# Splitting the feed-forward weights on ScalarE and VectorE instead of GpSimd, a piece per image pair, in a vision-tower kernel

## The chip, the cores and the metric

The kernel runs on one core of one Trainium2 chip. The metric is the device time of one execution in microseconds, as the median of several runs. The engines are TensorE (PE in the profile; PEld is its weight load), VectorE (DVE), ScalarE (ACT), GpSimd (POOL) and SyncE (SP), each with its own queue of instructions that runs in order; they meet at semaphores only.

## The reference, cut to what matters

Sixteen images become 36 tokens each of 256 features. Then come four blocks, each added to the running state `h`:

```python
h = tokenize(x)
h = h + attention(layernorm(h))
h = h + expert_ffn(layernorm(h))
h = h + linear_attention_block(layernorm(h))
h = h + routed_moe(layernorm(h))
```

The second, `_L0_ffn_ref`, picks one expert per image and runs it over that image's tokens:

```python
last = hidden_states[:, -1, :]
logits = gelu(last @ Wp1 + bp1) @ Wp2 + bp2
sel = argmax(softmax(logits), axis=-1)
h = gelu(einsum('bsh,bhf->bsf', hidden_states, W1[sel]) + b1[sel][:, None, :])
reasoned = einsum('bsf,bfh->bsh', h, W2[sel]) + b2[sel][:, None, :]
return hidden_states + 0.3 * (reasoned @ Wo + bo)
```

The third, `_L1_attn_ref`, ends in a feed-forward part of its own, `h = gelu(layer_norm(x) @ w1 + b1)` and `x + h @ w2 + b2`, with w1 of 256 x 1024 and w2 of 1024 x 256. The change is about when and where these last two matrices are prepared.

## The kernel before, in words

All tokens lie in SBUF with the features on the partitions (`CH` = 2 chunks of 128) and the 576 tokens along the free axis, in two halves. Where fp32 accuracy is wanted at a higher matmul rate, an operand is split: `hi` is the operand rounded to fp32r, `lo` the difference, and `exact` makes three matmuls of them. So w1 and w2 (`fw1`, `fw2` in SBUF, 128 x 2048 each) need `fw1_hi`, `fw1_lo`, `fw2_hi`, `fw2_lo` before the feed-forward part of the third block. Before the change GpSimd makes them, in four pieces of 128 x 1024: a cast (L669) and a subtraction (L671) for each, behind its split of the linear attention's weights (L655, L657). TensorE waits for all four lower pieces at L2171 (`fw_lo` at 2 * CH), ahead of the first product with them.

The work beside that split is the second block, the expert feed-forward. It goes over `PAIRS` = 8 pairs of images as a software pipeline, a loop over `p` written out for each engine by hand:

- TensorE, iteration p: `load_expert(p)` (two registers from `pick`, loaded by its queue), `rows_up(p)` (8 matmuls of L1986 and two bias matmuls of L1992), `turn_rows(p-1)` (transposes of the gelu's result, L2003), `rows_down(p-2)` (L2013 and 16 matmuls of L2017), `turn_out(p-3)` (transposes of `rr`, L2027). At p = 3 `turn_hot(1)` (L1919) follows, which brings the one-hot choice of images 8 to 15.
- ScalarE, iteration p: the copy of the result p-3 from PSUM to `rr` (L900), the gelu of pair p (L906), `second_matrix(p-1)`, which copies the second image's w2 to `w2s` (L885). At p = 2, behind these, it loads the table of exp, computes the exponentials of the expert predictor for the second half (L854), and loads the table of gelu again (L913, L915). At p = 3 it ends with `one_hot_columns(1)` (L859). `rows_up(4)` needs these columns for its bias matmuls.
- VectorE, iteration p: `first_matrix(p+1)` (copies w1 of the second image, L1320), the copy of `turn_out(p-4)` to `rT` (L1339), the copy of `turn_rows(p-1)` to `hgT` (L1346). At p = 3 `predictor_pick(1)` and `one_hot(1)` come first (L1277 to L1285). At p = 3 and 4 `residual` comes last (L1291), two instructions and a wait for the second.

PSUM bank 4 holds the result of one `rows_down`, so `rows_down(p)` waits for the copy of the result before (`f2_ready` at p). Bank 5 holds one `turn_out`, so `turn_out(p)` waits for VectorE's copy of the one before (`r_ready` at p):

```python
pe.wait_ge(S["f2_ready"], p)          # rows_down(p), p >= 1
...
pe.wait_ge(S["f2_ready"], p + 1)      # turn_out(p)
if p >= 1:
    pe.wait_ge(S["r_ready"], p)
```

Of the kernel before, what the change touches and what calls it, by code (L numbers as in the profile page):

```python
# [31 lines left out]
F32 = mybir.dt.float32  # L32
# [3 lines left out]
ALU = mybir.AluOpType  # L36
ACT = mybir.ActivationFunctionType
AX = mybir.AxisListType

IMGS, SEQ, EMB, PATCH = 16, 36, 256, 768  # L40
TOK = IMGS * SEQ
CH = EMB // 128
HALVES = 2
HT = TOK // HALVES
PAIRS = IMGS // 2
# [130 lines left out]
def tower(nc, patches, w_proj, w_kqv, cols, consts, consts2, wp1, wp2, w1x, b1x, w2x, b2x, wo,  # L176
          qkv_w, kv_b, out_w, ffn_w1, ffn_w2, route_w, moe_gu, moe_down, out):
    with ExitStack() as ctx:
        def sb(name, shape, dt=F32, where=ctx):
            return where.enter_context(nc.sbuf_tensor(name, shape, dt))  # L180
# [9 lines left out]
        ps = ctx.enter_context(nc.psum_tensor("ps", [128, 8, 512], F32))  # L190
# [64 lines left out]
        with ExitStack() as reg:  # L255

            fw1_lo = sb("fw1_lo", [128, CH, DFF], F32R, where=reg)
            fw2_lo = sb("fw2_lo", [128, DC, EMB], F32R, where=reg)
        with ExitStack() as reg:
            fw1 = sb("fw1", [128, CH, DFF], where=reg)  # L260
            fw2 = sb("fw2", [128, DC, EMB], where=reg)
# [26 lines left out]
        with ExitStack() as reg:  # L288
            w1s = sb("w1s", [128, 2, CH, FFN], where=reg)
            w2s = sb("w2s", [128, 2, FC, EMB], where=reg)  # L290
            fw1_hi = sb("fw1_hi", [128, CH, DFF], F32R, where=reg)
            fw2_hi = sb("fw2_hi", [128, DC, EMB], F32R, where=reg)
# [21 lines left out]
        rr = sb("rr", [128, 2, EMB])  # L314
# [81 lines left out]
        S = {}  # L396
# [70 lines left out]
        def value_block(t, b, o):  # L467
# [2 lines left out]
            dst = vbd[rows, i0:i0 + 4, :, HD * o:HD * o + HD].rearrange("p i j d -> p (i j) d")  # L470
            return dst, ps[rows, 4 * t + 2 + b, :].rearrange("p (i d) -> p i d", d=HD)

        def lower_part(j, part):

            if j < POOL_LOW:
                return S["w_lo_pool"], sum(PIECES) * j + sum(PIECES[:part + 1])
            return S["w_lo_dve"], DVE_LOW.index((j, part)) + 1
# [105 lines left out]
        def _(pool):  # L583
# [46 lines left out]
            for p in range(PAIRS + 3):  # L630
# [25 lines left out]
            pool.wait_ge(S["kv_hi"], 2)  # L656
            pool.tensor_tensor(kv_lo, qkv[:, :, EMB:], kv_hi[:, :, :].bitcast(F32), ALU.subtract)\  # L657
                .then_inc(S["kv_lo"], 1)

            pool.wait_ge(S["pv_mm"], PAIRS)  # L660
            pool.wait_ge(S["fw_in"], 32)

            n = 0
            for raw, upper, lower in ((fw1, fw1_hi, fw1_lo), (fw2, fw2_hi, fw2_lo)):
                for k in range(CH):
                    width = raw.shape[1] // CH
                    part = slice(k * width, (k + 1) * width)
                    n += 1
                    pool.tensor_copy(upper[:, part, :], raw[:, part, :]).then_inc(S["fw_hi"], 1)  # L669
                    pool.wait_ge(S["fw_hi"], n)  # L670
                    pool.tensor_tensor(lower[:, part, :], raw[:, part, :], upper[:, part, :].bitcast(F32),  # L671
                                       ALU.subtract).then_inc(S["fw_lo"], 1)

            def split_weights(j):

# [53 lines left out]
        def _(act):  # L729
# [7 lines left out]
            def square(k, t):  # L737
                act.wait_ge(norm_dve[t], NORM_DVE["centre", k])
                act.activation(sq[:, :, half(t)], xc[:, :, half(t)], ACT.Square).then_inc(norm_act[t], 1)  # L739
# [107 lines left out]
            def predictor_gelu(t):  # L847
                act.wait_ge(S["p1_mm"], t + 1)
                act.activation(act8[:, t, :], ps[:, NORM_BANK[1][t], 0:8], ACT.Gelu, bias=col("bp1"))\
                   .then_inc(S["p1_act"], 1)  # L850

            def predictor_exp(t):
                act.wait_ge(S["p2_logit"], t + 1)
                act.activation(ex8[:, t, :], lg[:, t, :], ACT.Exp, bias=nmx[:, t:t + 1],  # L854
                               accum_out=sm8[:, t:t + 1]).then_inc(S["p2_exp"], 1)

            def one_hot_columns(t):
                act.wait_ge(S["hot_mm"], t + 1)
                act.activation(hotT[:, 8 * t:8 * t + 8, :], ps[0:PARTS * EXP, NORM_BANK[1][t], 64:72].unsqueeze(2)  # L859
                               .to_broadcast([PARTS * EXP, 8, SLOT]), ACT.Copy).then_inc(S["hot_columns"], 1)  # L860
# [16 lines left out]
            def second_matrix(p):  # L877

                act.wait_ge(S["pick_ready"], p // HPAIRS + 1)
                if p >= 2:  # L880

                    act.wait_ge(S["f2_mm"], p - 1)
                r = (2 * p + 1) % 8
                e = act.value_load(pick[r:r + 1, p // HPAIRS, 0:1], min_val=0, max_val=EXP - 1)
                act.activation(w2s[:, p % 2, :, :], w2a[:, bass.ds(e, 1), :, :], ACT.Copy).then_inc(S["w2_copied"], 1)  # L885


            act.wait_ge(S["w2a_in"], 32)

            act.wait_ge(S["pad_ready"], 1)  # L890
# [1 line left out]
                act.dma_start(xd.rearrange("(b p) f -> p b f", p=TILE)[:, :, EMB], pad_id[:, :].bitcast(F32))\  # L892
                   .then_inc(S["prefilled"], 16)
            for p in range(PAIRS + 3):
                if p >= 3:
                    act.wait_ge(S["f2_mm"], p - 2)
                    if p >= 5:

                        act.wait_ge(S["f2_t"], p - 4)
                    act.activation(rr[:, (p - 3) % 2, :], ps[:, 4, 0:EMB], ACT.Copy).then_inc(S["f2_ready"], 1)  # L900
                if p < PAIRS:
                    act.wait_ge(S["f1_mm"], p + 1)
                    if p >= 2:

                        act.wait_ge(S["f1_t"], p - 1)
                    act.activation(hg[:, p % 2, :], ps[:, p % 2, :], ACT.Gelu).then_inc(S["f1_gelu"], 1)  # L906
                if p == 1:
                    predictor_gelu(1)
                if 1 <= p <= PAIRS:
                    second_matrix(p - 1)  # L910

                if p == 2:
                    act.preload_act_table_set("natural_log_exp_and_others")  # L913
                    predictor_exp(1)
                    act.preload_act_table_set("gelu_and_others")  # L915
                if p == 3:
                    one_hot_columns(1)

                if p == PAIRS - 1:
                    act.preload_act_table_set("natural_log_exp_and_others")  # L920
                if p == PAIRS + 1:
                    square(2, 0)
# [202 lines left out]
        def _(dve):  # L1125
# [155 lines left out]
            def one_hot(t):  # L1281

                dve.wait_ge(S["pick_ready"], t + 1)
                link(dve.tensor_copy(pickf[:, t:t + 1], pick[:, t, 0:1]))
                dve.tensor_scalar(hot[:, t, :], const("iota")[0:8, :], pickf[:, t:t + 1], None, ALU.is_equal)\  # L1285
                   .then_inc(S["hot_ready"], 1)
# [21 lines left out]
            def first_matrix(p):  # L1308

                dve.wait_ge(S["pick_ready"], p // HPAIRS + 1)  # L1310
                if p == 0:

                    dve.wait_ge(S["pv_mm"], PAIRS)
                if p >= 2:

                    dve.wait_ge(S["f1_mm"], p - 1)
                r = (2 * p + 1) % 8
                e = dve.value_load(pick[r:r + 1, p // HPAIRS, 0:1], min_val=0, max_val=EXP - 1)
                part = slice(0, 1 if p == 0 else CH)
                dve.tensor_copy(w1s[:, p % 2, part, :], w1a[:, bass.ds(e, 1), part, :]).then_inc(S["w1_copied"], 1)  # L1320

            first_matrix(0)
            one_hot(0)
            centre(1, 1, h)

            for p in range(PAIRS + 4):
                if p == 3:
                    predictor_pick(1)
                    one_hot(1)
                if p + 1 < PAIRS:  # L1330
                    first_matrix(p + 1)
                if p == 0:
                    scale(1, 1, xn)
                if p >= 4:
                    dve.wait_ge(S["f2_t"], p - 3)
                    src = ps[:, 5, 0:2 * 128].rearrange("p (c i s) -> p c i s", c=CH, i=2)
                    dst = rT[:, :, 2 * (p - 4) * SEQ:2 * (p - 3) * SEQ].rearrange("p c (i s) -> p c i s", i=2)
                    for c in range(CH):
                        last = dve.tensor_copy(dst[:, c], src[:, c, :, 0:SEQ])  # L1339
                    last.then_inc(S["r_ready"], 1)  # L1340
                if 1 <= p <= PAIRS:
                    dve.wait_ge(S["f1_t"], p)
                    if p >= 3:

                        dve.wait_ge(S["f2_mm"], p - 2)
                    dve.tensor_copy(hgT[:, (p - 1) % 2, :, :],  # L1346
                                    ps[:, 2 + (p - 1) % 2, :].rearrange("p (k n) -> p k n", k=FC))\
                       .then_inc(S["f1_T_ready"], 1)

                if p == 2:  # L1350
                    predictor_logits(1)
                if 3 <= p < 3 + HALVES:
                    residual(p - 3)

                if p == PAIRS - 1:
                    add_ffn(0)
                    sum_up(0)
                if p == PAIRS:
                    centre(2, 0, h)
                if p == PAIRS + 1:  # L1360
                    sum_squares(0)
# [1183 lines left out]
```

## Time and profile before

| | |
|---|---|
| median of 3 runs | 304.32 us (303.04 to 304.6) |
| the profiled execution | 302.91 us |
| its span on the core | 301.1 us |
| TensorE busy | 282.6 us, 94% of the span |
| granted TensorE clock, mean | 0.993 |

The span is the stretch from the first to the last instruction in the trace. Times of single instructions are from this one execution, counted from the start of the span. The profiled execution's own time is 1.81 us longer than its span.

### The profile page before, as it was taken

Reading aid. Unit: us, or ns where it says so; the run is one execution under the profiler, and the core shown is the slowest. Engines: PE = TensorE matmul, PEld = TensorE weight load, DVE = VectorE, ACT = ScalarE, POOL = GpSimd, SP = SyncE. Lnnn points to the kernel's source line nnn. Section 1 sums busy time; section 2 is a strip of 40 time slices with the busy share of each in tenths; the row PEclk is TensorE's granted clock in tenths of the full one; section 3 lists DMA queues with packets and bytes.
Section 4 is the critical chain, followed back from the end, with each engine's and each line's share of the span. In section 5 each row is a group of like instructions: output and inputs, shape, how many; then the busy total and the mean of one; then the engine's idle time right before and its main releaser. Section 6 shows DMA issues by size and latency. Waiting matters only on the chain.

```text
span 301.1 us, 6592 instructions
## 1 busy us (share of the span) xinstructions
PE 282.6 (94%) x2337; PEld 228.9 (76%) x2337; DVE 193.6 (64%) x434; ACT 163.5 (54%) x321; POOL 127.1 (42%) x128
## 2 busy tenths in 40 slices
PE   8998999989899999999998999899999999999991
PEld 6877876766343455767767988889998999999890
DVE  0754876644568415799967796769458876664236
ACT  3635757663673452657434775566785765444300
POOL 7187277511799000100000079966799243322400
PEclk9999999999999999999999999999999999999997
DMA  7999400004999980910004000094319732221153
GB/s 242 399 444 446 194 1 5 2 2 139 386 224 194 222 136 0 370 76 0 2 0 149 2 0 2 0 343 158 87 55 347 258 87 68 94 70 39 51 158 97
DMA packets 24175, 41.79 MB, mean 139 GB/s; under 512 B 8048, under 2 KB 17880, under 8 KB 23632
## 3 DMA queue, kind: packets, MB, share of 16 engines
q1 hardware_dynamic: 15328, 34.11, 34.7%
q10 hardware_dynamic: 7168, 3.76, 5.7%
q0 software_dynamic: 1648, 3.50, 3.5%
q8 instruction: 20, 0.33, 0.4%
q14 instruction: 11, 0.09, 0.1%
HBM read 31.18 MB, written 10.19 MB: 137 GB/s over the span
## 4 chain that ended last, share of the span: by engine, by line
PE 65%; DVE 13%; ACT 8%; DMA 6%; issue 5%; POOL 2%; ACTq 1%; SPq 1%; DVEq 0%; POOLq 0%
PE ps L1774 8%; PE ps L1776 8%; PE ps L1775 8%; PE ps L2017 4%; PE ps L1746 4%; PE ps L1986 4%; PE ps L1859 3%; PE ps L1756 3%; PE ps L1768 3%; PE ps L1873 3%; PE ps L1837 2%; PE ps L1742 2%; POOL xd L712 2%; PE ps L2406 2%; DMA xd<-rows,place 1%
## 5 line engine op out<-in xcount | busy, mean ns | idle before, releaser
L683 POOL TENSOR_TENSOR wslot<-wraw,wslot 128x352 fp32r<-128x352 f32 (+1 forms) x34 | 35.6, 1048 | 2.5
L725 POOL DMA_INDIRECT yd<-yrow,xrow x16 | 17.9, 1118 | 35.1 <-ACT yrow L1090 35.1
L699 POOL CAST rows<-cst 96x6 uint32<-96x6 f32 x2 | 0.3, 191 | 53.0 <-DVE xlo L1171 53.0
L1774 PE MATMUL ps<-wslot,xT_hi 128*128 x64 | 22.0, 343 | 0.0
L953 ACT ACTIVATE wslot<-wraw 128x1408 fp32r<-128x1408 f32 (+1 forms) x19 | 21.3, 1122 | 0.7 <-issue 0.7
L1776 PE MATMUL ps<-wslot,xT_hi 128*128 x64 | 20.7, 323 | 0.0
L1775 PE MATMUL ps<-wslot,xT_lo 128*128 x64 | 20.6, 323 | 0.0
L1986 PE MATMUL ps<-w1a,xn 128*64 x32 | 15.6, 605 | 0.6 <-issue 0.6
L1986 PE MATMUL ps<-w1s,xn 128*64 128x512 f32 x32 | 15.6, 605 | 0.0
L2017 PE MATMUL ps<-w2a,hgT 128*64 x64 | 15.5, 385 | 0.0
L2017 PE MATMUL ps<-w2s,hgT 128*64 128x256 f32 x64 | 15.5, 385 | 0.0
L1774 PE MATMUL ps<-xhi,wslot 128*128 128x288 f32 (+1 forms) x48 | 15.3, 319 | 0.0
L1774 PE MATMUL ps<-wslot,hT_hi 128*128 (+1 forms) x48 | 14.8, 309 | 0.2 <-DVE hT_lo L1707 0.2
L1699 DVE TENSOR_TENSOR hp<-sil_t,ps 128x352 f32<-128x352 f32 x16 | 8.3, 518 | 10.2 <-PE ps L1776 4.8
L712 POOL DMA_INDIRECT xd<-rows,place x12 | 11.5, 962 | 6.8 <-issue 5.9
L1775 PE MATMUL ps<-xhi,wslot 128*128 128x288 f32 (+1 forms) x48 | 14.1, 295 | 0.0
L1776 PE MATMUL ps<-xlo,wslot 128*128 128x288 f32 (+1 forms) x48 | 14.1, 294 | 0.0
L1082 ACT ACTIVATE hT_hi<-ps 128x384 fp32r<-128x384 f32 x16 | 7.9, 491 | 11.1 <-PE ps L2406 11.1
L1742 PE MATMUL ps<-pad 128*128 128x256 f32 x44 | 12.7, 436 | 1.1 <-POOL pad L584 1.1
L739 ACT ACTIVATE sq<-xc 128x576 f32<-128x576 f32 x10 | 6.9, 685 | 12.6 <-DVE xc L1137 12.6
L1775 PE MATMUL ps<-wslot,hT_lo 128*128 (+1 forms) x48 | 13.4, 280 | 0.0
L1776 PE MATMUL ps<-wslot,hT_hi 128*128 (+1 forms) x48 | 13.4, 279 | 0.0
(303 smaller groups left out, 939.1 us busy)
## 6 DMA issues: line engine op xcount, KB each, us to landing
xd<-pad SPq DMA_DIRECT2D x1, 6144.0 KB, 39.7
wraw<-moe_gu SPq DMA_DIRECT2D x7, 704.0 KB, 5.8
w1a<-w1x SPq DMA_DIRECT2D x1, 4096.0 KB, 15.7
w2a<-w2x SPq DMA_DIRECT2D x1, 4096.0 KB, 25.0
wraw<-moe_down SPq DMA_DIRECT2D x6, 384.0 KB, 5.7
wraw<-moe_gu ACTq DMA_DIRECT2D x3, 704.0 KB, 6.6
xrow<-xd SPq DMA_DIRECT2D x16, 128.5 KB, 2.1
fw<-ffn_w SPq DMA_DIRECT2D x2, 1024.0 KB, 9.1
```

What stands on the lines that cost most here:

```text
L683: pool.tensor_tensor(lo[:, piece], raw[:, piece], hi[:, piece].bitcast(F32), ALU.subtract)\
L712: pool.indirect_dma_start(xd, bass.IndirectOffsetOnAxis(place[:, t, k, c:c + 1], 0), tok_rows[t][:, k, c, :], None).then_inc(x_out[t], 16)
L725: pool.indirect_dma_start(yd, bass.IndirectOffsetOnAxis(xrow[t % ROW_SLOTS][:, EMB:EMB + 1].bitcast(U32), 0), yrow[:, t % 2, :], None).the ...
L953: act.activation(hi, raw, ACT.Copy).then_inc(S["w_hi"], 1)
L1742: pe.matmul(ps[:, bank, 0:EMB], pad[:, 0:128], pad[:, :], start=True, stop=True)
L1746: last = pe.matmul(ps[:, bank, 0:HT], w[:, k, 128 * m:128 * m + 128], x[:, k, half(t)], start=(k == 0), stop=(k == ks - 1))
L1756: last = pe.matmul(ps[:, NORM_BANK[k][t], 0:HT], ones_mean, part, start=(part is parts[0]), stop=(part is parts[-1]))
L1774: pe.matmul(bank, whi, xh, start=first, stop=False)
L1775: pe.matmul(bank, wlo, xh, start=False, stop=False)
L1776: return pe.matmul(bank, whi, xl, start=False, stop=final)
L1986: pe.matmul(ps[64 * i:64 * i + 64, p % 2, :], xn[:, k, slot(2 * p + i)], up_weights(p, i, k), start=(k == 0), stop=False)
L2017: last = pe.matmul(ps[64 * i:64 * i + 64, 4, 0:EMB], hgT[:, p % 2, k, 64 * i:64 * i + 64], down_weights(p, i, k), start=False, stop=(k == ...
```

## The change

GpSimd no longer makes the upper and lower parts of `fw1` and `fw2`. The new helper `feed_part(n)` names piece n (0 to 3). ScalarE makes the upper part of piece p-3 with an ACTIVATE (Copy) at the end of its iterations p = 3 to 6 (`feed_high`), at p = 3 ahead of `one_hot_columns(1)`; VectorE makes the lower part of piece p-4 in its iterations p = 4 to 7 (`feed_low`), behind the copy to `hgT` and, at p = 4, ahead of `residual(1)`. The copy of a result to `rr` becomes the helper `result_copy(p)`. That of result 0 moves from the start of iteration 3 to iteration 2, ahead of the two table loads; the others stay. GpSimd's waits for `pv_mm` and `fw_in` go away, ScalarE waits for `fw_in`, and VectorE waits for `fw_hi`.

```diff
--- before.py
+++ after.py
@@ -470,6 +470,13 @@
             dst = vbd[rows, i0:i0 + 4, :, HD * o:HD * o + HD].rearrange("p i j d -> p (i j) d")
             return dst, ps[rows, 4 * t + 2 + b, :].rearrange("p (i d) -> p i d", d=HD)
 
+        def feed_part(n):
+
+            lower, upper, raw = ((fw1_lo, fw1_hi, fw1), (fw2_lo, fw2_hi, fw2))[n // CH]
+            width = raw.shape[1] // CH
+            part = slice(n % CH * width, n % CH * width + width)
+            return lower[:, part, :], upper[:, part, :], raw[:, part, :]
+
         def lower_part(j, part):
 
             if j < POOL_LOW:
@@ -657,20 +664,6 @@
             pool.tensor_tensor(kv_lo, qkv[:, :, EMB:], kv_hi[:, :, :].bitcast(F32), ALU.subtract)\
                 .then_inc(S["kv_lo"], 1)
 
-            pool.wait_ge(S["pv_mm"], PAIRS)
-            pool.wait_ge(S["fw_in"], 32)
-
-            n = 0
-            for raw, upper, lower in ((fw1, fw1_hi, fw1_lo), (fw2, fw2_hi, fw2_lo)):
-                for k in range(CH):
-                    width = raw.shape[1] // CH
-                    part = slice(k * width, (k + 1) * width)
-                    n += 1
-                    pool.tensor_copy(upper[:, part, :], raw[:, part, :]).then_inc(S["fw_hi"], 1)
-                    pool.wait_ge(S["fw_hi"], n)
-                    pool.tensor_tensor(lower[:, part, :], raw[:, part, :], upper[:, part, :].bitcast(F32),
-                                       ALU.subtract).then_inc(S["fw_lo"], 1)
-
             def split_weights(j):
 
                 done = sum(PIECES) * j
@@ -885,6 +878,20 @@
                 act.activation(w2s[:, p % 2, :, :], w2a[:, bass.ds(e, 1), :, :], ACT.Copy).then_inc(S["w2_copied"], 1)
 
 
+            def result_copy(p):
+
+                act.wait_ge(S["f2_mm"], p + 1)
+                if p >= 2:
+
+                    act.wait_ge(S["f2_t"], p - 1)
+                act.activation(rr[:, p % 2, :], ps[:, 4, 0:EMB], ACT.Copy).then_inc(S["f2_ready"], 1)
+
+            def feed_high(n):
+
+                act.wait_ge(S["fw_in"], 32)
+                _, upper, raw = feed_part(n)
+                act.activation(upper, raw, ACT.Copy).then_inc(S["fw_hi"], 1)
+
             act.wait_ge(S["w2a_in"], 32)
 
             act.wait_ge(S["pad_ready"], 1)
@@ -892,12 +899,8 @@
                 act.dma_start(xd.rearrange("(b p) f -> p b f", p=TILE)[:, :, EMB], pad_id[:, :].bitcast(F32))\
                    .then_inc(S["prefilled"], 16)
             for p in range(PAIRS + 3):
-                if p >= 3:
-                    act.wait_ge(S["f2_mm"], p - 2)
-                    if p >= 5:
-
-                        act.wait_ge(S["f2_t"], p - 4)
-                    act.activation(rr[:, (p - 3) % 2, :], ps[:, 4, 0:EMB], ACT.Copy).then_inc(S["f2_ready"], 1)
+                if p >= 4:
+                    result_copy(p - 3)
                 if p < PAIRS:
                     act.wait_ge(S["f1_mm"], p + 1)
                     if p >= 2:
@@ -909,7 +912,10 @@
                 if 1 <= p <= PAIRS:
                     second_matrix(p - 1)
 
+                if 3 <= p < 3 + 2 * CH:
+                    feed_high(p - 3)
                 if p == 2:
+                    result_copy(0)
                     act.preload_act_table_set("natural_log_exp_and_others")
                     predictor_exp(1)
                     act.preload_act_table_set("gelu_and_others")
@@ -1319,6 +1325,12 @@
                 part = slice(0, 1 if p == 0 else CH)
                 dve.tensor_copy(w1s[:, p % 2, part, :], w1a[:, bass.ds(e, 1), part, :]).then_inc(S["w1_copied"], 1)
 
+            def feed_low(n):
+
+                dve.wait_ge(S["fw_hi"], n + 1)
+                lower, upper, raw = feed_part(n)
+                dve.tensor_tensor(lower, raw, upper.bitcast(F32), ALU.subtract).then_inc(S["fw_lo"], 1)
+
             first_matrix(0)
             one_hot(0)
             centre(1, 1, h)
@@ -1347,6 +1359,8 @@
                                     ps[:, 2 + (p - 1) % 2, :].rearrange("p (k n) -> p k n", k=FC))\
                        .then_inc(S["f1_T_ready"], 1)
 
+                if 4 <= p < 4 + 2 * CH:
+                    feed_low(p - 4)
                 if p == 2:
                     predictor_logits(1)
                 if 3 <= p < 3 + HALVES:
```

## Rows read from the trace of the kernel before

**Rows 1.** The page of the profile, busy time of each engine over the span.
```profile
PE 282.6 (94%) x2337; PEld 228.9 (76%) x2337; DVE 193.6 (64%) x434; ACT 163.5 (54%) x321; POOL 127.1 (42%) x128
```

**Rows 2.** Timeline of TensorE: start, duration (us), line, [idle before it <- releaser].
```profile
84.63 0.38 PE L2017 MATMUL ps<-w2a,hgT 128*64 x1
...
87.00 0.66 PE L2003 MATMUL ps<-cst,hg 128*128 128x128 f32 x4
87.97 0.29 PE L2013 MATMUL ps<-bias_parts,hotT 24*64 24x256 bf16 x2 [0.31 <-ACT rr L900]
...
90.54 0.64 PE L1986 MATMUL ps<-w1a,xn 128*64 x1
...
92.41 0.40 PE L1992 MATMUL ps<-bias_parts,hotT 24*64 24x512 bf16 x2
92.74 0.66 PE L2003 MATMUL ps<-cst,hg 128*128 128x128 f32 x4
93.33 0.29 PE L2013 MATMUL ps<-bias_parts,hotT 24*64 24x256 bf16 x2
...
95.57 0.41 PE L2027 MATMUL ps<-cst,rr 128*128 128x128 f32 x2
96.35 0.64 PE L1986 MATMUL ps<-w1a,xn 128*64 x1 [0.37 <-issue]
...
101.60 0.64 PE L1986 MATMUL ps<-w1a,xn 128*64 x1
...
106.86 0.64 PE L1986 MATMUL ps<-w1a,xn 128*64 x1
```

**Rows 3.** Timeline of ScalarE over the same pairs, same columns.
```profile
84.44 1.28 ACT L913 ACT_TABLE_LOAD   x1
...
86.14 1.28 ACT L915 ACT_TABLE_LOAD   x1
87.44 0.38 ACT L900 ACTIVATE rr<-ps 128x256 f32<-128x256 f32 x1
87.72 0.59 ACT L906 ACTIVATE hg<-ps 128x512 f32<-128x512 f32 x1
88.19 1.06 ACT L885 ACTIVATE w2s<-w2a 128x1024 f32 x1
90.65 0.59 ACT L859 ACTIVATE hotT<-ps 24x512 bf16<-24x512 f32 x1 [1.40 <-PE ps L1919]
```

**Rows 4.** Timeline of VectorE over the same pairs.
```profile
87.55 1.78 DVE L1285 TENSOR_SCALAR hot<-cst,pickf 8x24 f32<-8x24 f32 x1
...
89.85 0.67 DVE L1346 COPY hgT<-ps 128x512 f32<-128x512 f32 x1
90.45 3.22 DVE L1291 SCALAR_TENSOR_TENSOR xs<-xn,bo,h 128x288 f32<-128x288 f32 x2
94.45 0.69 DVE L1320 COPY w1s<-w1a 128x1024 f32 x1 [0.78 <-DVE xs L1291]
95.06 0.36 DVE L1339 COPY rT<-ps 128x72 f32<-128x72 f32 x2
```

**Rows 5.** Timeline of GpSimd over the same pairs.
```profile
81.93 1.51 POOL L669 CAST fw_hi<-fw 128x1024 fp32r<-128x1024 f32 x1
...
86.94 2.36 POOL L671 TENSOR_TENSOR fw_lo<-fw,fw_hi 128x1024 fp32r<-128x1024 f32 x1
...
90.91 2.44 POOL L671 TENSOR_TENSOR fw_lo<-fw,fw_hi 128x1024 fp32r<-128x1024 f32 x1
```

**Rows 6.** Source views: every execution of a line, duration ns min/median/max.
```profile
L1285 DVE TENSOR_SCALAR hot<-cst,pickf x2: 225/1003/1781, 71.4 to 87.5; 8x24 f32<-8x24 f32 x2
...
L1291 DVE SCALAR_TENSOR_TENSOR xs<-xn,bo,h x4: 504/1206/2610, 90.5 to 97.6; 128x288 f32<-128x288 f32 x4
...
L763 ACT ACTIVATE kq_hi<-kqv x1: 1060/1060/1060, 14.3 to 14.3; 128x1024 fp32r<-128x1024 f32 x1
```

**Rows 7.** Groups of VectorE's instructions: mean ns after the busy time.
```profile
L1178 DVE TENSOR_TENSOR X_lo<-X,X_hi 128x576 fp32r<-128x576 f32 x5 | 3.8, 751 | 0.0
```

## The prediction

> **What bounds the kernel now.** I read the page first. TensorE is busy 282.6 us of a span of 301.1 [rows 1], so time can come only from its waits or from engines that hold it up. The chain of waits, the next view, runs nearly unbroken through TensorE in this block, except between 84 and 97 us. The timelines of the four engines show why.
>
> TensorE works through the pairs at a steady beat: `rows_up(6)` starts at 101.60 and `rows_up(7)` at 106.86, so a pair takes 5.26 us [rows 2]. Two things disturb the beat.
>
> First, between `turn_rows(2)` at 87.00 and `rows_down(1)` at 87.97 there is a hole, which the row puts down to ScalarE's copy to `rr`. Where nothing is late, `rows_down` starts 93.33 - 92.74 = 0.59 us after `turn_rows` [rows 2]. Undisturbed it would have been 87.59: the hole costs 0.38 us. The copy was late because both table loads, 84.44 to 87.42, stood ahead of it [rows 3], although the result it copies was complete at 84.63 + 0.38 = 85.01 [rows 2].
>
> Second, `rows_up(4)` starts at 90.54, `rows_up(5)` at 96.35: 5.81 us instead of 5.26, so 0.55 us lost. Just ahead, `turn_out(1)` starts at 95.57, after VectorE's copy to `rT` (two instructions, 95.06 to 95.42), for which it waits; TensorE's queue, stopped at that wait, then reads the next expert's registers, 0.37 us [rows 2, 4]. VectorE was late because of GpSimd: the one-hot instruction took 1.78 us from 87.55 and ended as GpSimd's subtraction ended (86.94 + 2.36 = 89.30); the two of `residual(0)`, 3.22 us, end at 93.67, just after GpSimd's next subtraction, 93.35 [rows 4, 5]. The other one-hot took 0.23 us and the shortest residual instruction 0.50 [rows 6].
>
> The two holes together are 0.93 us, and no other part of the eight pairs departs from the beat by more than the work that stands in it. The holes are what the change can win.
>
> **The change part by part.**
>
> *Result 0 copied ahead of the table loads.* The copy takes 0.38 us [rows 3] and can start when the result is there, 85.01, say 85.06, so the first table load starts at 85.46 instead of 84.44: 1.02 us later. TensorE finds `f2_ready` at 85.44, long before 87.59. Gain 0.38 us. Everything behind on ScalarE is 1.02 us later until it meets its next wait: the second table load ends at 88.44, not 87.42; the gelu of pair 3 runs until 89.05, and `w2s` of pair 2 until about 90.0 (they overlap a little, as at 87.72 and 88.19). `turn_rows(3)` needs that gelu at 92.74 - 0.38 = 92.36, and `rows_down(2)` needs `w2s` at 92.95: both are early. The pick is at most 1.02 us later too: the one-hot starts by 87.55 + 1.02 = 88.57 and ends by 88.80 (0.23 us), against 89.33 before [rows 4, 6]. `turn_hot(1)`, which stands just ahead of `rows_up(4)`, now comes at about 90.1: 1.3 us to spare.
>
> *GpSimd's eight instructions go.* They lay beside everything; GpSimd's next work waits for the eighth pair. What they give back is VectorE's time: 1.55 us on the one-hot and 2.2 us on `residual(0)`, whose two should take 2 x 0.50. New VectorE course, at the latest: `w1s` of pair 4 from 88.57 + 0.78 = 89.35 to 90.04, if its register load keeps to the 0.78 us seen before 94.45 [rows 4], needed from 90.16; `hgT` to 90.7; `residual(0)` to 91.7; a register load, 0.78; `w1s` of pair 5 to 93.2; `rT` of result 0 at 93.6. `turn_out(1)` comes at about 95.1 and finds it. Gain 0.55 us, the whole second hole, since the queue no longer stops.
>
> *Four upper parts on ScalarE.* The trace has this instruction on these shapes: the cast of 128 x 1024 to fp32r took 1.06 us [rows 6]. In the steady iterations ScalarE's work is 0.38 + 0.59 + 1.06 [rows 3] and now 1.06, so 3.09 us in a beat of 5.26. The order matters more than the sum. The gelu can run when `rows_up` ends, 92.41 + 0.40 - 90.54 = 2.3 us into the beat [rows 2]; then gelu, `w2s` and the new copy end at 2.3 + 0.59 + 1.06 + 1.06 = 5.0. The next result is there about then, and its copy is needed only 2.8 us into the next beat. Hidden, with 2.5 us of slack. The tight place is p = 3: the new copy runs 90.0 to 91.0, and the one-hot columns, behind it on the queue, 91.0 to 91.6 (0.59 us before [rows 3]). TensorE wants them for the bias matmuls at 92.41 - 0.38 = 92.03. Slack 0.43 us. If a register load ahead of `w2s` shows in full (0.78 as on VectorE), 0.35 us is lost; if not, nothing. I take nothing, because before 88.19 none showed. The new wait for `fw_in` costs nothing: GpSimd's first cast, behind the same wait, ran at 81.93 [rows 5].
>
> *Four lower parts on VectorE.* The nearest row is a subtraction of 128 x 576 to fp32r, 0.751 us [rows 7]; in proportion 1.34 us for 1024 columns, which is the upper bound as a fixed part is in it; below, the bound is 0.751. I take 1.25. A steady iteration is 0.69 + 0.36 + 0.67 [rows 4] + 1.25 + 0.78 (register load) = 3.75 us of 5.26. Queued behind `feed_low` are `residual(1)`, the next `w1s` and the next `rT`. The last has the least slack: `turn_rows` ends 92.74 + 0.66 - 90.54 = 2.9 us into the beat, `hgT` 3.5, the new one 4.8, then 0.78 + 0.69 + 0.36 bring `rT` to 6.6, 1.4 into the next beat; `turn_out` asks at 5.26 - 0.4 = 4.9. At p = 4 `residual(1)` adds 1.0, still early. `fw_hi` is made an iteration before, so that wait is over. The last lower part ends at 106.86 - 0.93 + 4.8 = 110.7. `add_ffn(0)`, behind it, waits for a product that TensorE starts after that beat, not before 111.2; L2171 lies behind the whole linear attention. Cost nothing at either bound.
>
> **The sum.** 0.38 + 0.55 = 0.93 us. After the eighth pair everything (weight loads by SP, GpSimd's memsets, the linear attention) is released by semaphores of this pipeline, so it shifts as a whole; I found no transfer there that was issued earlier and is waited for. The profiled execution would be 302.91 - 0.93 = 301.98. The runs' median lies 1.41 us above that execution, and keeps the distance: 304.32 - 0.93 = 303.39, so 303.4. This is 0.3% of the time. About 0.5%, 1.5 us, is what a measurement of this kernel can tell from no change.
>
> **Rivals.**
>
> *A. ScalarE brings the one-hot columns late (the other sign).* Place: L1992 of pair 4 on TensorE. The columns come at 91.6 against 92.03. Each microsecond later than that is lost one for one; the change loses from 0.43 + 0.93 = 1.36 us of further delay on, and is slower by over 0.5% from 2.9. A register load in full gives 0.35 lost: 303.7, chance 0.13. For a real loss ScalarE's switches between tables would have to cost more behind the copy than they do now. The rows speak against it: 86.14 + 1.28 is followed by an instruction at 87.44 [rows 3], and the work ahead of the loads is done before them in both orders. If both switches had a hidden part as long as the load, 2 x 1.28, the columns came at 94.2, 2.1 us late: 304.32 - 0.93 + 2.1 = 305.5. Chance 0.03, and 0.03 for an unseen stall of this size elsewhere on ScalarE or VectorE.
>
> The Trainium skill (ScalarE: Activation LUTs, What ACT_TABLE_LOAD costs) gives a switch a drain of about 1.38 us besides the load of 1.283, for every change to a different set; by it the sum would be an estimated loss of about 1.4 us, not a gain. The trace agrees on the load and shows no drain between load and next instruction.
>
> *B. Only one hole closes.* The first is surest, as its releaser is named. The second stays in part if VectorE's course is later than I lay it out, for instance if the long durations are not GpSimd's doing. For: GpSimd's spans are rough. Against: two long instructions end within 0.05 and 0.35 us of its own. Then 304.32 - 0.38 = 303.9. Chance 0.10.
>
> *C. No change.* The 0.93 us is given back at a later meeting with something that does not shift, such as a DMA. Time 304.3. Chance 0.09.
>
> **How the numbers follow.** Forecast 0.62, A 0.16 with 0.03 beside it, B 0.10, C 0.09. The predicted time is the forecast's. The median of three runs moves: they spread 1.56 us around 304.32, so I give each case 0.9 us either way. The range 302.4 to 304.8 then takes in the forecast, B, C and the cheap half of A and leaves out the losses. Faster by over 0.5% means below 302.8; the sum does not reach it, only the spread of runs does, 0.2. Slower by over 0.5%, above 305.84, needs the dear half of A or the stall beside it: 0.06. Within 0.5%: 0.74.
>
> **What would show it.** In the profile after: the copy to `rr` before the first of the two table loads, and that load about 1 us later; `rows_down(1)` 0.59 us after `turn_rows(2)`; the one-hot near 0.23 us; `rows_up(4)` to `rows_up(5)` 5.26 us; ScalarE's new copies at 1.06 us and VectorE's new subtractions near 1.25; GpSimd idle from 82 us to the eighth pair; and the eighth result 0.9 us earlier. It would be wrong if the bias matmuls of pair 4 wait for ScalarE, if `turn_out` waits for `rT` in a pair behind 5, or if the gain of the eighth pair is gone by the span's end.

## The result, and the profile after

The change made the kernel faster: 301.51 us against 303.96 us, medians of eight runs each, ratio 0.9921 with a 95% interval of 0.9895 to 0.9948. That is 2.4 us, where 0.93 was forecast, and below the range that was given. The profiled execution took 301.59 us, its span is 299.8. The runs of the changed kernel lie between 300.65 and 301.9; those of the kernel before between 302.8 and 306.1, so the spread shrank too.

The timeline of TensorE after (start, duration, line). L2017 is `turn_rows`, L2027 and L2006 are the bias matmuls of `rows_down` and `rows_up`.

```profile
87.57 0.66 PE L2017 MATMUL ps<-cst,hg 128*128 128x128 f32 x4
88.15 0.30 PE L2027 MATMUL ps<-bias_parts,hotT 24*64 24x256 bf16 x2
...
92.60 0.40 PE L2006 MATMUL ps<-bias_parts,hotT 24*64 24x512 bf16 x2
92.93 0.66 PE L2017 MATMUL ps<-cst,hg 128*128 128x128 f32 x4
...
98.19 0.66 PE L2017 MATMUL ps<-cst,hg 128*128 128x128 f32 x4
...
113.61 0.60 PE L2017 MATMUL ps<-cst,hg 128*128 128x128 f32 x4
```

Both holes of [rows 2] are closed. `rows_down(1)` follows `turn_rows(2)` after 0.58 us, and pair 3 to pair 4 (92.93 to 98.19) takes 5.26. The bias matmuls of pair 4, at 92.60, waited for nothing. As a measure of the whole stretch I take the distance from `turn_rows(2)` to `turn_rows(7)`: 113.61 - 87.57 = 26.04 us after, 113.96 - 87.00 = 26.96 in the first profile of before.

The timeline of ScalarE after; its starts have to be read 0.57 us earlier to compare with [rows 3], since `rows_up(3)` began at 85.42 here and at 84.85 before. Most of this is the start of the kernel: VectorE's first token instruction came at 14.60 us before and at 15.23 here, and between 14.49 and 15.35 in the fourteen profiles of all kernels below.

```profile
85.64 0.38 ACT L887 ACTIVATE rr<-ps 128x256 f32<-128x256 f32 x1 [0.68 <-PE ps L2031]
86.04 1.28 ACT L919 ACT_TABLE_LOAD   x1
...
87.75 1.28 ACT L921 ACT_TABLE_LOAD   x1
...
89.53 1.05 ACT L878 ACTIVATE w2s<-w2a 128x1024 f32 x1
90.48 1.05 ACT L893 ACTIVATE fw_hi<-fw 128x1024 fp32r<-128x1024 f32 x1
91.43 0.57 ACT L852 ACTIVATE hotT<-ps 24x512 bf16<-24x512 f32 x1
```

Less these 0.57 us, the first table load starts at 85.47 (forecast 85.46), and the one-hot columns (L852) run from 90.86 to 91.43 (forecast 91.0 to 91.6) behind the new copy of 1.05 us. No register load showed in full ahead of `w2s`, and nothing stands between a table load and the instruction behind it: 87.75 + 1.28 = 89.03, and the next starts at 89.04.

The timeline of VectorE after.

```profile
88.83 0.23 DVE L1291 TENSOR_SCALAR hot<-cst,pickf 8x24 f32<-8x24 f32 x1
89.64 0.69 DVE L1326 COPY w1s<-w1a 128x1024 f32 x1 [0.58 <-issue]
...
90.85 0.94 DVE L1297 SCALAR_TENSOR_TENSOR xs<-xn,bo,h 128x288 f32<-128x288 f32 x2
...
93.17 0.37 DVE L1351 COPY rT<-ps 128x72 f32<-128x72 f32 x2
...
94.23 1.22 DVE L1332 TENSOR_TENSOR fw_lo<-fw,fw_hi 128x1024 fp32r<-128x1024 f32 x1
```

The one-hot takes 0.23 us where it took 1.78, `residual(0)` 0.94 where it took 3.22 [rows 4], and a lower part 1.22 us (taken: 1.25).

So in these pairs the profile after shows what the prediction said: 0.92 us less than in the first profile of before. The question is where the other 1.5 us between the medians come from.

### The profile page after: what moved, and what is told of

Its sections match the earlier page's. It is cut to its first block, busy times and chain, and to the rows that moved or that the text cites. A ratio compares the mean times of both kernels' runs of the same rounds, so it can differ in the third digit from the quotient of the medians.

```text
span 299.8 us, 6591 instructions
## 1 busy us (share of the span) xinstructions
PE 281.2 (94%) x2337; PEld 228.0 (76%) x2337; DVE 194.8 (65%) x438; ACT 167.6 (56%) x325; POOL 111.5 (37%) x120
## 4 chain that ended last, share of the span: by engine, by line
PE 66%; DVE 12%; ACT 6%; DMA 6%; issue 4%; POOL 2%; SPq 2%; ACTq 0%; DVEq 0%; POOLq 0%
PE ps L1788 8%; PE ps L1790 8%; PE ps L1789 8%; PE ps L2031 5%; PE ps L2000 4%; PE ps L1760 4%; PE ps L1770 3%; PE ps L1873 3%; PE ps L1782 3%; PE ps L1887 3%; PE ps L1851 2%; PE ps L1756 2%; DMA X<-patches 2%; POOL xd L705 2%; PE ps L2420 2%
```

## The experiments

Two theories at first. **Theory 1**: GpSimd's subtractions hit VectorE at different moments in each execution, and the first profile of before was a mild case. **Theory 2**: the pairs are worth 0.93 us in every execution, and the rest comes from elsewhere. All kernels were compared with the kernel before on their own chip. For each profile the table gives the distance from `turn_rows(2)` to `turn_rows(7)`, less the 26.04 us of the changed kernel: the time lost in these pairs. g1, g2 and g3 are single executions, so they have no ratio.

| kernel | ratio to before (95% interval) | profiled execution, us | lost in the pairs, us |
|---|---|---|---|
| before, first profile | | 302.91 | 0.92 |
| before, e0 | 0.9996 (0.9968 to 1.0025) | 302.55 | 0.86 |
| before, g1 | | 303.25 | 1.67 |
| before, g2 | | 303.29 | 1.83 |
| before, g3 | | 305.94 | 3.41 |
| changed, first profile | 0.9921 (0.9895 to 0.9948) | 301.59 | 0 |
| changed, f1 | 0.9926 (0.9902 to 0.9950) | 301.43 | 0.00 |
| e1, copy alone | 1.0009 (0.9979 to 1.0038) | 303.94 | 1.69 |
| e2, split alone | 0.9940 (0.9917 to 0.9962) | 301.25 | 0.40 |
| e3, GpSimd still busy | 1.0018 (0.9995 to 1.0041) | 305.77 | 4.37 |
| f2, four small memsets | 1.0001 (0.9977 to 1.0024) | 304.36 | 3.66 |
| f3, GpSimd later | 0.9948 (0.9923 to 0.9973) | 302.10 | 0.00 |
| f4, GpSimd 1.8 us later | 1.0052 (1.0029 to 1.0075) | 305.48 | 3.65 |
| g4, GpSimd memsets | 0.9944 (0.9912 to 0.9977) | 301.72 | 0.24 |

**The kernel before, again (e0).**

> The kernel before, unchanged, profiled and timed once more against itself. Theory 1 (variable collisions): GpSimd's subtractions meet VectorE's instructions differently in each execution, so this profile shows holes between TensorE's pairs 3 and 6 whose sum is not 0.93 us, 1.5 to 4 us where the time is above 304. Theory 2 (fixed collisions): the starts of rows_up(3) to rows_up(6) lie 5.69, 5.81 and 5.25 us apart as in the first profile, within 0.1, and any other difference of time lies outside the pairs. Ratio 1.000, interval within 0.4% either way, under both.

Its profile repeats the first one, with 0.86 us lost. By itself this spoke for theory 2. But its time, 302.55, is the second lowest of its twelve runs (302.5 to 306.38): the profile again shows a cheap execution.

**The copy alone (e1).** The kernel before with

```diff
-                if p >= 3:
+                if p >= 4:
...
                 if p == 2:
+                    result_copy(0)
                     act.preload_act_table_set("natural_log_exp_and_others")
```

> Only result 0 copied ahead of the table loads; GpSimd still splits the weights. Both theories close the first hole, 0.38 us. Theory 1: the collisions stay, and with them most of the measured 2.4 us: ratio 0.9985 to 1.000. Theory 2: 0.38 us and an unchanged second hole of 0.55: ratio 0.9987. A rival (theory 3: the copy itself brings the whole gain, for instance because the later pick chain no longer meets GpSimd): ratio near 0.993.

Ratio 1.0009: the copy alone gives nothing that can be measured, and theory 3 falls. The ratio does not separate the other two, as its interval holds 0.9987 too; the profile does. The first hole did close, but what it gave was lost behind it. TensorE's timeline:

```profile
87.95 0.30 PE L2018 MATMUL ps<-bias_parts,hotT 24*64 24x256 bf16 x2
...
90.51 0.18 PE L1924 MATMUL ps<-cst,hot 8*24 8x8 f32 x1
91.25 0.64 PE L1991 MATMUL ps<-w1a,xn 128*64 x1 [0.56 <-issue]
...
96.69 0.41 PE L2032 MATMUL ps<-cst,rr 128*128 128x128 f32 x2 [0.48 <-ACT rr L894]
```

`rows_down(1)` came at 87.95, 0.59 us after `turn_rows(2)`. But `turn_hot(1)` (90.51) waited for VectorE's one-hot, which GpSimd's subtraction blocked until 88.67 + 1.78 = 90.45; TensorE's queue, stopped there, then read the next expert's registers, 0.56 us. The second hole stayed: `turn_out(1)` at 96.69, `rT` done at 96.54. (Its row names `rr`, but the copy that ended at 96.64 is that of result 2, for which `turn_out(1)` does not wait.)

**The split alone (e2).** The changed kernel with result 0 copied at the start of iteration 3 as before:

```diff
-                if p >= 4:
+                if p >= 3:
                     result_copy(p - 3)
...
-                    result_copy(0)
```

> Only the split moved to ScalarE and VectorE; result 0 copied behind the table loads as before. Theory 1: about 2.0 us of the measured 2.4, ratio 0.9935. Theory 2: 0.55 us, ratio 0.998. Theory 3: ratio 0.998 or above. In the profile the first hole (0.38 us ahead of rows_down(1)) stays under all.

Ratio 0.9940, close to what theory 1 asked for (0.9935); theory 2's 0.998 lies outside the interval. Of the two holes the first stayed, 0.40 us. The copy is then worth the rest, 0.9926 (f1) against 0.9940, which is 0.4 us; but the two intervals overlap, so this size rests on the profile.

**GpSimd still busy (e3).** The changed kernel, with GpSimd doing four casts and four subtractions of 128 x 1024 on constants into two dead tiles; SP's weight loads behind the eighth pair wait for them too, but they are done at 96.39, long before that pair.

```diff
+            for n in range(2 * CH):
+                raw = cst[:, 0:1024].rearrange("p (c n) -> p c n", c=2)
+                pool.tensor_copy(idle_hi, raw).then_inc(S["idle"], 1)
+                pool.wait_ge(S["idle"], 2 * n + 1)
+                pool.tensor_tensor(idle_lo, raw, idle_hi.bitcast(F32), ALU.subtract).then_inc(S["idle"], 1)
+                pool.wait_ge(S["idle"], 2 * n + 2)
```

> The changed kernel, with GpSimd still executing four casts and four subtractions of 128 x 1024 at the old place, on constants and into two dead tiles, so that it occupies itself and what it shares with VectorE as before while its results are not used. Theory 1: most of the gain over before is gone, ratio 0.997 to 1.001, and VectorE's instructions from 82 to 97 us are again up to 2.4 us long. Theory 2: 0.5 us lost at most, ratio about 0.9935 to 0.994 against before. If GpSimd's work never mattered, ratio 0.992.

Ratio 1.0018: the whole gain is gone, and a little more than theory 1's upper end. ScalarE and VectorE do all the split here as in the changed kernel, so the gain is neither in their doing it nor in when the weights are ready. It is in what GpSimd does not do. VectorE's timeline:

```profile
87.55 1.36 DVE L1296 TENSOR_SCALAR pr<-ex,rs 8x8 f32<-8x8 f32 x1
...
90.39 2.59 DVE L1339 COPY w1s<-w1a 128x1024 f32 x1 [0.37 <-issue]
...
93.50 3.20 DVE L1310 SCALAR_TENSOR_TENSOR xs<-xn,bo,h 128x288 f32<-128x288 f32 x2
```

The copy to `w1s` took 2.59 us (0.69 after the change), the two of `residual(0)` 3.20, and `pr`, 64 numbers, 1.36.

**The changed kernel again (f1).**

> The changed kernel itself, against before on the same chip as the variants below. Ratio 0.992 (0.9895 to 0.995). Of this, theory 1 (GpSimd's subtractions meet VectorE at a moment that the landing of the DMA of fw2 sets, 10.2 us after issue in two profiles of before and 11.5 in others) puts some 1.5 to 2 us into the pairs on average; theory 2 puts 0.9 us there in every execution.

Ratio 0.9926, with the distance of 26.04 us once more.

**Four small instructions (f2).** The kernel before with four memsets of 8 x 1 on VectorE:

```diff
+                if 4 <= p < 4 + 2 * CH:
+                    dve.memset(spare[:, p - 4:p - 3], 0.0)
```

> The kernel before with four memsets of 8 x 1 added to VectorE's queue where the change puts feed_low (its iterations 4 to 7), into a tile that nothing reads. The step from GpSimd's memset of vx to the first hid_hi of the feed-forward part was 43.70 to 43.73 us in three kernels with before's VectorE program and 43.33 to 43.38 in three with the changed one. If the position of VectorE's later instructions in its program sets this (theory P), it is 43.35 here and the ratio 0.9988; if the GpSimd split or its lack does, 43.7 and 1.000.

The step from GpSimd's memset of `vx` to the first `hid_hi` was 43.37 us: theory P holds. Over all profiles it is 43.33 to 43.38 in the six whose VectorE program has the four extra instructions (after, f1, e2, e3, g4, f2), and 43.70 to 43.73 in the eight others. The place is VectorE's first `hid_hi`; its timelines in e0, in the changed kernel and in f2:

```profile
163.39 0.46 DVE L1492 CAST hid_hi<-ps 128x288 fp32r<-128x288 f32 x1 [0.97 <-ACT ps L992]
```

```profile
162.76 0.46 DVE L1506 CAST hid_hi<-ps 128x288 fp32r<-128x288 f32 x1 [0.62 <-ACT ps L998]
```

```profile
166.03 0.46 DVE L1495 CAST hid_hi<-ps 128x288 fp32r<-128x288 f32 x1 [0.62 <-ACT ps L993]
```

With before's program VectorE stands idle 0.97 us there, of which 0.35 follow the moment that releases it in the others. So 0.35 us of the gain come from the four instructions' being there, whatever they do. It isn't given back behind: from this `hid_hi` to the end of the span it is 137.0 us on average in the six profiles and 137.3 in the eight. The ratio, 1.0001, shows none of it; its interval reaches to 0.9977 and allows the 0.9988. So this term rests on the profiles.

This profile brought more: its time was 304.36 and 3.66 us were lost in the pairs, although GpSimd's work was before's own.

**GpSimd's split later (f3).** e1 with the start of the split put off until `rows_up(5)` is done:

```diff
+            pool.wait_ge(S["f1_mm"], PAIRS - 2)
             pool.wait_ge(S["pv_mm"], PAIRS)
             pool.wait_ge(S["fw_in"], 32)
```

> Result 0 copied ahead of the table loads, and GpSimd keeps the whole split but starts it only when rows_up(5) is done (f1_mm at 6, about 97 us), where VectorE has 2.4 us of idle time in each pair. Theory 1: the subtractions then meet VectorE where it has slack; the starts of rows_up 3 to 6 lie 5.3 and 5.26 us apart as after the change, and the ratio is 0.993 to 0.996, unless the last subtractions, until about 113 us, hold add_ffn(0) or the copies to hgT. If GpSimd's work costs the same wherever it stands: ratio 0.9985 to 1.001.

Ratio 0.9948, nothing lost in the pairs. GpSimd does all of its old work here, but where VectorE has time. VectorE's timeline shows one blocked instruction:

```profile
99.69 2.66 DVE L1326 COPY w1s<-w1a 128x1024 f32 x1
```

This `w1s` is needed by `rows_up(7)` at 106.5, so its 2.66 us cost nothing. By the medians (302.10 and 301.35) f3 is 0.75 us behind f1; 0.35 of it is theory P's, as f3 has before's VectorE program, and the profiles don't place the other 0.4.

**GpSimd's split 1.8 us later (f4).** The kernel before with two memsets ahead of the split:

```diff
+            pool.memset(q[:, :, 0:576], 0.0).then_inc(S["idle"], 1)
+            pool.wait_ge(S["idle"], 1)
+            pool.memset(q[:, :, 0:384], 0.0)
```

> The kernel before with GpSimd's split started some 1.6 us later by two memsets into a dead tile. Theory 1: the moment matters; the sum of the two holes is not 0.93 us but another number between 0 and 3.5, and the time differs from before by as much less before's own average: from 1.5 us faster to 2 us slower. Theory 2: holes and time as before, ratio 1.000.

Ratio 1.0052, all twelve runs at 304.19 or above. The medians are 305.34 and 303.66. The same work, moved by 1.8 us, costs 1.7 us more: the moment decides, as theory 1 says, and theory 2 (ratio 1.000) falls. The memsets themselves held up nothing: VectorE's three instructions beside them took 0.14, 0.16 and 0.14 us, as in the other profiles. In this profile the pairs lost 3.65 us; VectorE's `pr`, 64 numbers, took 2.15.

**Three more profiles of before (g1 to g3).**

> The kernel before, unchanged, profiled a third time. Two profiles of it (302.91 and 302.55 us) had holes of 0.98 and 0.92 us in rows_up 3 to 5; a kernel with the same GpSimd work, its time 304.36, had 4.6, because GpSimd's subtraction had started 0.02 us ahead of VectorE's first small instruction of the pick chain instead of behind it. If this happens in before too, a profile with a time near 304 or above shows starts of rows_up(3), (4), (5) near 8 and 7.2 us apart and one near 302.5 shows 5.7 and 5.8. If the slower executions of before have another cause, the distances are 5.7 and 5.8 whatever the time.

> The kernel before once more. As for the profile ahead of it: distances near 8 and 7.2 us with a time near 304 or above, 5.7 and 5.8 with a time near 302.5.

> The kernel before once more, the same two outcomes: distances near 8 and 7.2 us with a time near 304 or above, or 5.7 and 5.8 with a time near 302.5.

The distances in these expectations were read off single matmuls, of which f2's trace lacks some; read off the transposes, f2's are 7.93 and 6.36 us, so its holes are 3.7 and not 4.6 us. g1 and g2 (303.25 and 303.29) lie between the two outcomes named, with 1.67 and 1.83 us lost; the third, 305.94, is the dear case: 7.67 and 6.35. Lost time and total go together, as in theory 1, though not all of the total is lost here: of the 3.4 us between the spans of g3 and e0, 2.55 lie in the pairs and 1.07 ahead of them, as g3 reached `turn_rows(2)` at 88.03 and e0 at 86.96. GpSimd's and VectorE's timelines in g3:

```profile
77.51 0.86 POOL L654 TENSOR_SCALAR kvb<-kvb 128x256 f32<-128x256 f32 x1 [7.89 <-DMA wout<-out_w]
...
87.14 2.35 POOL L671 TENSOR_TENSOR fw_lo<-fw,fw_hi 128x1024 fp32r<-128x1024 f32 x1
...
90.56 2.35 POOL L671 TENSOR_TENSOR fw_lo<-fw,fw_hi 128x1024 fp32r<-128x1024 f32 x1
```

```profile
77.59 0.92 DVE L1157 TENSOR_TENSOR xn<-xc,rstd 128x576 f32<-128x576 f32 x1 [3.89 <-ACT rstd L745]
...
87.41 2.11 DVE L1277 TENSOR_SCALAR pr<-ex,rs 8x8 f32<-8x8 f32 x1
...
90.99 2.47 DVE L1320 COPY w1s<-w1a 128x1024 f32 x1 [0.48 <-issue]
...
93.97 3.21 DVE L1291 SCALAR_TENSOR_TENSOR xs<-xn,bo,h 128x288 f32<-128x288 f32 x2
```

And in e0, the cheap case:

```profile
76.67 1.77 POOL L654 TENSOR_SCALAR kvb<-kvb 128x256 f32<-128x256 f32 x1 [8.01 <-DMA wout<-out_w]
...
86.83 2.36 POOL L671 TENSOR_TENSOR fw_lo<-fw,fw_hi 128x1024 fp32r<-128x1024 f32 x1
```

```profile
76.63 0.76 DVE L1157 TENSOR_TENSOR xn<-xc,rstd 128x576 f32<-128x576 f32 x1 [3.89 <-ACT rstd L745]
...
86.31 0.47 DVE L1277 TENSOR_SCALAR pr<-ex,rs 8x8 f32<-8x8 f32 x1
```

In e0 VectorE's `xn` started at 76.63, 0.04 us ahead of GpSimd's `kvb`, which then took 1.77 us; in g3 `kvb` was 0.08 us ahead and took 0.86. Measured from `rows_up(3)` (84.81 in e0, 85.88 in g3), GpSimd's second subtraction starts at 2.02 us in e0 and at 1.26 in g3. There it is 0.27 us ahead of `pr` (87.14, 87.41), which is blocked until 89.52; in e0 `pr` started 0.52 us ahead of the subtraction and met only the end of the cast before it (until 86.75), 0.47 us. Everything of the pick chain is late, `w1s` meets the next subtraction (2.47 us), and TensorE waits:

```profile
93.51 0.64 PE L1986 MATMUL ps<-w1s,xn 128*64 128x512 f32 x1 [0.83 <-DVE w1s L1320]
```

In g1 and g2 `kvb` was first too, but the weights' transfers landed later: GpSimd waited 1.87 us for them (0.42 in g3) and was late again. There its subtraction (87.70 in g1) met `w1s` (88.14), which took 2.48 us.

All profiles with GpSimd's eight instructions at their old place fall into three cases. In the first profile of before and in e0, `xn` was first, and 0.92 and 0.86 us were lost. `kvb` first and the transfer late, a wait of 1.83 to 1.87 us: g1, g2 and e1, with 1.67, 1.83 and 1.69. `kvb` first and the transfer early, a wait of 0.42 to 0.45: g3, f2 and e3, with 3.41, 3.66 and 4.37. What decides the landing no run shows.

**Memsets on GpSimd (g4).** e3 with fourteen memsets in place of the casts and subtractions:

```diff
+            for n in range(14):
+                pool.memset(q[:, :, 0:576], 0.0).then_inc(S["idle"], 1)
+                pool.wait_ge(S["idle"], n + 1)
```

> The changed kernel with fourteen memsets of 128 x 1152 (about 1.06 us each, 15 us together) on GpSimd at the old place, into a dead tile. GpSimd is as busy as before the change, but reads no tensor. If what VectorE waits for is GpSimd's reading of two tensors in SBUF, VectorE's residual instructions stay at 0.94 us for the two and the ratio is 0.9925; if any GpSimd work blocks it, its instructions are up to 1 us longer and the ratio lies at 0.995 to 1.0.

Both answers are partly right. VectorE's timeline:

```profile
91.23 0.93 DVE L1305 SCALAR_TENSOR_TENSOR xs<-xn,bo,h 128x288 f32<-128x288 f32 x2
92.94 1.55 DVE L1334 COPY w1s<-w1a 128x1024 f32 x1 [0.78 <-DVE xs L1305]
```

And GpSimd's:

```profile
83.53 16.84 POOL L672 MEMSET q<- 128x1152 f32 x14 [1.86 <-DMA fw<-ffn_w]
```

The residual instructions, which read two tensors, keep their 0.93 us beside memsets. The copy to `w1s` is stretched from 0.69 to 1.55. So reading tensors is what blocks most, and memsets stretch copies too. The pairs lost 0.24 us, the median is 301.58. The interval of the ratio holds both answers' numbers, so this rests on the rows.

## Why the prediction was wrong

**Result 0 copied early: right in the profile, 0.38 us.** Every time of ScalarE's chain came within 0.1 us. With the split moved it is worth 0.40 us (e2's profile). While GpSimd's subtractions stay, no gain shows in the runs (1.0009), and in e1's one profile the time it freed was spent at the next blocked instruction.

**GpSimd's eight instructions go: the mechanism right, the size wrong.** This is the step that failed. "Gain 0.55 us, the whole second hole" took the collisions of one execution as those of every one. In five profiles of before the pairs lost 0.92, 0.86, 1.67, 1.83 and 3.41 us, on average 1.74. With the split alone moved 0.40 stay (e2), so the split's term is about 1.74 - 0.40 = 1.3 us. This is an estimate from five draws that lie up to 2.55 us apart, uncertain by about 0.5. The tell-tale rows were at hand: an instruction that ends within 0.05 us of another engine's, and a subtraction at 86.94 that starts 0.60 us behind `pr` and meets the one-hot only [rows 4, 5]. I read them as a price, and they were one draw of it. VectorE's rows of the first profile in between:

```profile
86.34 0.54 DVE L1277 TENSOR_SCALAR pr<-ex,rs 8x8 f32<-8x8 f32 x1
...
87.11 0.08 DVE L1279 MATCH_VALUE_LOAD pick<-mx,pr 8x8 f32 x1
87.19 0.15 DVE L1279 FIND_INDEX8 pick<-mx,pr 8x8 uint32<-8x8 f32 x1
87.37 0.14 DVE L1284 CAST pickf<-pick 8x1 f32<-8x1 uint32 x1
```

The last three start while the subtraction runs (86.94 to 89.30) and are not held up; the one-hot behind them is. So it counts which instruction meets the subtraction, and not only when. One reading in rival B is off by a little: `residual(0)` ends at 93.67, 0.32 us behind the subtraction and not 0.35; nothing hangs on it.

**The anchor to the median.** "The runs' median lies 1.41 us above that execution, and keeps the distance" was wrong for the same reason. Of that distance, 1.74 - 0.92 = 0.82 us was the missing part of the term, and 0.36 is that the median of three runs lay above that of eight (303.96). The eight runs of before spread over 3.3 us, the eight after over 1.25, and there the profiled execution lies 0.08 us above the median.

**Four upper and four lower parts: right, nothing.** 1.05 and 1.22 us each, all hidden, the last lower part done at 111.22 less the 0.57 of the later start, 110.65 (forecast 110.7).

**Not foreseen: 0.35 us from VectorE's program.** The sum had that everything behind the eighth pair "shifts as a whole". It shifted by more, as f2's profile shows.

Together 1.74 + 0.35 = 2.1 us, against 2.45 and 2.31 by the medians of the two comparisons and 1.6 to 3.2 by the first one's interval. What is left is within that interval. The spans of the profiles say the same: the five of before are 301.74 us on average, the two of the changed kernel 299.70, 2.04 apart. Of this, 1.74 lie in the pairs and 0.45 behind them, and -0.15 ahead, where before happened to start earlier. The profiles' other difference is 0.55 us less from GpSimd's last store to the first sum of chosen rows (6.36 for 6.91); this step is 6.24 to 6.91 over all profiles and 6.29 to 6.91 over those of before, so I don't count it.

**The rivals.** A did not happen: TensorE's bias matmuls came at 92.60 - 0.57 = 92.03, and nothing waited. The Trainium skill's drain (ScalarE: Activation LUTs, What ACT_TABLE_LOAD costs) would have made them late; no trace here shows it for these loads. B's doubt, that the long durations might not be GpSimd's doing, is answered by e3. C did not happen.

## What to carry to other kernels

Where an engine off the critical path blocks another, its price is not what one profile shows: here it depended on which engine started first, by less than 0.1 us, and on when a transfer landed, and moving the work by 1.8 us changed the kernel's median by 1.7. Take several profiles, and read a wide spread of the runs as a sign of such a collision and as part of what removing it may gain. The cure need not be other engines: starting the same work where the blocked engine has slack, with the early copy (f3), gave 1.6 of the 2.3 us. And when two edits are made together, test each alone: here the early copy gave nothing that could be measured without the moved split.

## What the runs showed of the hardware

- A GpSimd subtraction of two tensors in SBUF (2.36 us) holds up some of VectorE's instructions that start during it until it ends, or up to 0.6 us past that: a `tensor_scalar` of 64 numbers (0.22 us alone, 2.11 in g3), the copy from SBUF to `w1s` (0.69 alone, 2.47 in g3), the `scalar_tensor_tensor` of `residual(0)` (0.94 for two alone, 3.22 before). It does not hold up others: the index search (0.15) and the cast of 8 numbers (0.14) in the rows above, or the copy from PSUM to `hgT`, 0.69 us at 79.30 in g1, inside GpSimd's subtraction from 78.61 to 81.29. The Trainium skill tells of a port pair that the two engines share (SBUF — State Buffer, Who interferes with whom): exclusive, whoever starts first. The trace agrees where `xn` started first in e0: `kvb` took 1.77 us for 0.86. Where `kvb` was first in g3, `xn` took only 0.92 for 0.76, less than a full wait for `kvb` would make it.
- GpSimd memsets (fourteen in 16.84 us) leave VectorE's `scalar_tensor_tensor` at 0.93 us for two, but stretch a copy from SBUF to SBUF from 0.69 us to between 1.25 and 1.55.
- Four more instructions on VectorE, more than 50 us earlier in its program, take 0.35 us off a gap at one of its later instructions, to within 0.05 us in all fourteen profiles. Why stays open.
